# The ends of two convolutions written out, and a feed-forward moved between the counts of a selection

**Trace summary.** The page is one execution under the profiler, slowest core; times in us unless marked ns, Lnnn a source line. Parts: engine busy times, 40 slices in busy tenths (PEclk is TensorE's granted clock), DMA queues, the critical chain, the costliest instruction groups (busy, mean ns, idle before and its releaser), DMA issues.

```text
span 2207.7 us, 39619 instructions
## 1 busy us (share of the span) xinstructions
PE 1693.9 (77%) x7203; PEld 1361.6 (62%) x7204; DVE 1149.4 (52%) x4020; ACT 371.0 (17%) x938; POOL 1511.5 (68%) x1588
## 2 busy tenths in 40 slices
PE   0277777777767766767679999989998999988881
PEld 0165556555545554555468888878777777777660
DVE  5654445444444343333356666666565555555446
ACT  2300000000000000000112222222222222222230
POOL 1377777777777777777577777777777777777500
PEclk9998899888888888887899999999999999999995
DMA  6633333333333333333233333333333333333203
GB/s 193 183 111 109 110 111 109 109 112 111 108 112 112 111 109 110 112 110 109 81 106 104 103 104 102 103 104 105 104 103 104 105 104 103 103 104 105 76 0 116
DMA packets 109339, 236.70 MB, mean 107 GB/s; under 512 B 28862, under 2 KB 58683, under 8 KB 109310
## 3 DMA queue, kind: packets, MB, share of 16 engines
q0 software_dynamic: 75392, 205.62, 31.9%
q1 hardware_dynamic: 19048, 19.22, 2.7%
q10 hardware_dynamic: 14870, 11.58, 1.6%
HBM read 216.94 MB, written 19.38 MB: 107 GB/s over the span
## 4 chain that ended last, share of the span: by engine, by line
POOL 44%; PE 25%; issue 18%; DVE 5%; DMA 4%; DVEq 2%; ACTq 1%; ACT 0%; POOLq 0%
POOL ring L283 44%; PE ps_agg L489 13%; PE ps_dn L583 4%; PE ps_up L590 4%; DMA ring<-conv_rows,idx 2%; DMA ring<-normed_rows,idx 2%; DVE S L768 1%; ACTq L305 1%; DVE xs L990 1%; PE ps_dn L581 1%; PE ps_o L553 1%; PE ps_o L621 1%; DMA acc<-in_dst 1%; DVE acc L776 0%; DVE ring L699 0%
## 5 line engine op out<-in xcount | busy, mean ns | idle before, releaser
L489 PE MATMUL ps_agg<-ring,S 128*128 x3136 | 869.7, 426 | 342.7 <-DMA ring<-normed_rows,idx 162.1
L489 PEld LDWEIGHTS ps_agg<-ring,S 128*128 128x128 f32 x3136 | 643.7, 212 | 511.0 <-issue 416.6
L283 POOL DMA_INDIRECT ring<-normed_rows,idx x784 | 752.0, 959 | 282.8 <-issue 234.1
L283 POOL DMA_INDIRECT ring<-conv_rows,idx x784 | 752.9, 960 | 256.2 <-issue 231.6
L776 DVE TENSOR_TENSOR acc<-acc,ps_agg x490 | 206.5, 421 | 651.3 <-PE ps_agg L489 601.1
L768 DVE TENSOR_SCALAR S<-iota,dstc,wc 128x128 f32<-128x128 int16 x1584 | 448.5, 363 | 153.9 <-issue 124.2
L489 PE MATMUL ps_agg<-ring,S_more 128*128 x768 | 192.2, 395 | 19.8 <-DVE S_more L768 18.1
L583 PE MATMUL ps_dn<-fw2s,hT 128*128 128x256 f32 x864 | 206.2, 393 | 0.0
L590 PE MATMUL ps_up<-xnT,fw1s 128*128 128x256 f32 x832 | 190.5, 382 | 1.2 <-ACT hT L400 1.2
L583 PEld LDWEIGHTS ps_dn<-fw2s,hT 128*128 128x128 f32 x864 | 163.4, 194 | 39.6 <-issue 18.6
L489 PEld LDWEIGHTS ps_agg<-ring,S_more 128*128 128x128 f32 x768 | 150.5, 199 | 54.0 <-issue 32.1
(11 more groups left out here) (175 smaller groups left out, 981.9 us busy)
## 6 DMA issues: line engine op xcount, KB each, us to landing
ring<-normed_rows,idx POOLq DMA_INDIRECT x784
ring<-conv_rows,idx POOLq DMA_INDIRECT x784
conv_rows<-rows ACTq DMA_DIRECT2D x50, 128.0 KB
out_rows<-xs SPq DMA_DIRECT2D x6, 896.0 KB
xs<-in_x SPq DMA_DIRECT2D x4, 1280.0 KB, 14.3
normed_rows<-acc SPq DMA_DIRECT2D x4, 1280.0 KB, 5.2
normed_rows<-acc SPq DMA_DIRECT2D x1, 1152.0 KB, 4.8
xs<-in_x SPq DMA_DIRECT2D x1, 1024.0 KB
```

Of the source, the lines that this page charges most:

```text
L283: pool.indirect_dma_start(out=ring[:, slot * TG + t, :], out_offset=None, in_=f_dram if l == 0 else t2_dram, in_offset=bass.IndirectOffset ...
L489: last = nc.tensor.matmul(to, select[:, t, :], moving, start=(t == 0), stop=(t == TG - 1))
```

**Old kernel.**

- median of 3 runs: 2211.76 us (2207.11 to 2212.53)
- the profiled execution, and its span: 2209.72 us, 2207.7 us
- busy PE / DVE / ACT / POOL: 1693.9 / 1149.4 / 371.0 / 1511.5 us
- chain that ended last: POOL gathers (L283): 44% of the span
- the same: PE, and issue: 25%, 18%
- last edge sums of the second convolution begin: 2083.78 us
- first of the 8 rounds' comparisons: 2146.56 us
- first of the 49 additions at the end: 2181.32 us

**Task.**

```python
def gcn(x, W, b):                       # aggregate over the edges
    return segment_sum(w[:, None] * (x @ W)[src], dst) + b
f = layernorm(x)
r = root_idx[0]                         # the one root node; the kernel uses row r of f, then row r of h1
h1 = gcn(f, W1, b1)
h2 = leaky(gcn(leaky(concat(h1, f[r])), W2, b2))
x  = x + leaky(concat(h2, h1[r]) @ Wl + bl)
n  = layernorm(x)
weights = n @ wr + br                   # router: one number per row
sel = the top 3124 rows by weight
y  = gelu(n[sel] @ fw1 + fb1) @ fw2 + fb2          # 256 -> 1024 -> 256
out = x + n;  out[sel] += weights[sel] * y
```

**Change tried.** The loops of both convolutions run NW steps. The one or two windows that are then still under way are finished in straight code, without the steps of windows that do not exist. The last window's feed-forward is 128 columns wide instead of 256. What is left of the feed-forward then (three `down`, two narrow `up`) is cut into eight pieces, and TensorE does one after each round's count product. VectorE starts the selection when the router's column of the last window is kept, and waits for `down_kept` only ahead of the 49 additions. The selection's scratch moves from hT and xn into the ring of gathered rows. In the first convolution the bias product stands ahead of the wait for zT. The output is stored from the last chunk to the first, the padding of acc, xs and wt is smaller, and GpSimd masks one router column rather than all.

```diff
-    A0 = SKEW
+    A0 = 3
-    X0 = SKEW - 1
+    X0 = 0
-        below = hflat[:, 0:CAND * NW].rearrange("p (j w) -> p j w", j=CAND)
-        us, scr, mgt, mtie, mw = (xn[:, i * NW:(i + 1) * NW] for i in range(5))
+        below = rflat[:, 0:CAND * NW].rearrange("p (j w) -> p j w", j=CAND)
+        us, scr, mgt, mtie, mw = (ring[:, 2 * TG + i, 0:NW] for i in range(5))
...
-        OUTCH = [(i, min(i + 7, NW)) for i in range(0, NW, 7)]
+        OUTCH = [(i, min(i + 7, NW)) for i in range(0, NW, 7)][::-1]
...
@@ ScalarE @@
-            rounds((stage_step0, turned_step0, rows_step0, y_step0), 1)
+            rounds((stage_step0, turned_step0, rows_step0, y_step0))
+            rows_step0(NW)
...
-            rounds((stage_step1, y_step1, norm_step1, o_step1), SKEW)
+            rounds((stage_step1, y_step1, norm_step1, o_step1))
+
+            act.wait_ge(xnT_done, NW + 1)
+            nc.scalar.activation(xnT[:, :, P:2 * P], ps_h[:, 0:D].rearrange("p (k n) -> p k n", k=KC), ACT.Copy).then_inc(xnT_ready, 1)
+            keep_ffn(NW)
+            act.wait_ge(up_done, NW + 1)
+            act.wait_ge(down_done, NW + 2)
+            gelu(0)
+            act.wait_ge(ln_ready, NW + 1)
+            nc.scalar.activation(xn[:, :], rows[:, :], ACT.Identity, scale=rinv1, bias=nmr1).then_inc(xn_ready, 1)
+            act.wait_ge(z_ready[1], NW + 1)
+            act.wait_ge(xnT_done, NW + 2)
+            nc.scalar.activation(yT[:, :, :], ps_h[:, 0:D].rearrange("p (k n) -> p k n", k=KC), ACT.Copy).then_inc(xnT_ready, 1)
+            nc.scalar.activation(flat(xs[:, X0:X0 + 1, :]), rows[:, :], ACT.Identity, scale=rstd1, bias=nmr1).then_inc(base_done, 1)
+            act.wait_ge(up_done, NW + 2)
+            gelu(1)
+            keep_ffn(NW + 1)
+            keep_ffn(NW + 2)
+            act.wait_ge(up_done, NW + 3)
+            gelu(0, P)
+            act.wait_ge(up_done, NW + 4)
+            gelu(1, P)
+            keep_ffn(NW + 3)
...
@@ TensorE @@
                 turn_sums(0, s)
-                pe.wait_ge(z_ready[0], s + 1)
+                second_layer(s)
+
+            def second_layer(s):
+
                 pe.wait_ge(o_kept[0], s + 1)
                 nc.tensor.matmul(ps_o[:, 0:D], ones[0:1, :], rootrow[0:1, :], start=True, stop=False)
+                pe.wait_ge(z_ready[0], s + 1)
...
-            rounds(0, (no_step, turn_step0, h_step0, no_step), 1)
+            rounds(0, (no_step, turn_step0, h_step0, no_step))
+            second_layer(NW)
...
-            rounds(1, (turn_step1, ffn_step_a, conv_step1, ffn_step_b), SKEW)
-
-
-            pe.wait_ge(o_kept[1], NW + SKEW + 1)
-            pe.wait_ge(router_kept, NW + SKEW)
+            rounds(1, (turn_step1, ffn_step_a, conv_step1, ffn_step_b))
+
+            pe.wait_ge(xnT_ready, NW + 1)
+            route(1)
+            pe.wait_ge(gelu_done[1], (NW + 1) // 2)
+            up(0)
+            pe.wait_ge(gelu_done[0], (NW + 1) // 2 + 1)
+            up(1)
+            pe.wait_ge(xn_ready, NW + 1)
+            pe.wait_ge(router_kept, NW + 1)
+            for k in range(KC):
+                last = nc.tensor.transpose(ps_h[:, k * P:(k + 1) * P], xn[:, k * P:(k + 1) * P], ident[:, :])
+            last.then_inc(xnT_done, 1)
+            pe.wait_ge(xnT_ready, NW + 2)
+            route(0, yT)
+
+            def last_down(window, done):
+
+                pe.wait_ge(down_kept, NW + 2 + done)
+                down_part(window, 0, HB)
+                yield
+                down_part(window, HB, HC)
+                yield
+
+            def last_ffn():
+
+                pairs = (NW + 1) // 2
+                pe.wait_ge(gelu_done[0], pairs + 1)
+                pe.wait_ge(gelu_done[1], pairs + 1)
+                yield from last_down(0, 0)
+                yield from last_down(1, 1)
+                up(0, yT, P)
+                yield
+                pe.wait_ge(gelu_done[0], pairs + 2)
+                up(1, yT, P)
+                yield
+                pe.wait_ge(gelu_done[1], pairs + 2)
+                yield from last_down(0, 2)
+
+            pieces = last_ffn()
+            pe.wait_ge(o_kept[1], NW + 1)
+            pe.wait_ge(router_kept, NW + 2)
             pe.wait_ge(count_ready, 1)
             nc.tensor.matmul(ps_o[:, 0:1], ones[:, :], small[:, 0:1], start=True, stop=True).then_inc(count_done, 1)
-            with pe.Fori(0, ROUNDS) as r:
+            for r in range(ROUNDS):
                 pe.wait_ge(count_ready, r + 2)
                 nc.tensor.matmul(ps_o[:, 0:CAND], ones[:, :], counts, start=True, stop=True).then_inc(count_done, 1)
+                next(pieces, None)
+            for _ in pieces:
+                pass
...
@@ VectorE @@
-            V.memset(acc[:, DUMMY + 1:A0 - 1, :], 0.0)
-            V.memset(xs[:, 0:X0, :], 0.0)
+            V.memset(acc[:, DUMMY + 1:A0, :], 0.0)
...
-            rounds(0, (z_step0, no_step, zero_step0, no_step), 1)
+            rounds(0, (z_step0, no_step, zero_step0, no_step))
+            z_step0(NW)
...
-            rounds(1, (x1_step, norm_step, router_step, no_step), SKEW)
+            rounds(1, (x1_step, norm_step, router_step, no_step))
+            x1_step(NW)
+            router_step(NW)
+            norm_rows(NW)
+            router_step(NW + 1)
...
-            dve.wait_ge(xnT_done, NW + SKEW + 1)
-            dve.wait_ge(down_kept, NW + SKEW + 1)
+            dve.wait_ge(router_kept, NW + 2)
```

More of the change, by code:

```diff
@@ L47, in gnn_ffn_kernel @@
     SKEW = 4
-    A0 = SKEW
+    A0 = 3
     NACC = A0 + NW + SKEW
     DUMMY = 0
-    X0 = SKEW - 1
+    X0 = 0
     NX = X0 + NW + 1
-    R0 = SKEW - 2
+    R0 = 0
     CBITS = 6
@@ L135, in gnn_ffn_kernel @@
         small = sb("small", [P, 8])
-        CAND = 15
-        hflat = hT[:, :, :].rearrange("p c n -> p (c n)")
-        below = hflat[:, 0:CAND * NW].rearrange("p (j w) -> p j w", j=CAND)
-        counts, chosen = hflat[:, CAND * NW:CAND * (NW + 1)], hflat[:, CAND * (NW + 1):CAND * (NW + 2)]
-        cand = hflat[:, CAND * (NW + 2):CAND * (NW + 3)].bitcast(i32)
-        bits = hflat[:, CAND * (NW + 3):CAND * (NW + 4)].bitcast(i32)
-        us, scr, mgt, mtie, mw = (xn[:, i * NW:(i + 1) * NW] for i in range(5))
         g_lo = stage[:, 0:NG].bitcast(i32)
@@ L151, in gnn_ffn_kernel @@
         EW = CH * P
+        CAND = 15
+        below = rflat[:, 0:CAND * NW].rearrange("p (j w) -> p j w", j=CAND)
+        counts, chosen = rflat[:, CAND * NW:CAND * (NW + 1)], rflat[:, CAND * (NW + 1):CAND * (NW + 2)]
+        cand = rflat[:, CAND * (NW + 2):CAND * (NW + 3)].bitcast(i32)
+        bits = rflat[:, CAND * (NW + 3):CAND * (NW + 4)].bitcast(i32)
+        us, scr, mgt, mtie, mw = (ring[:, 2 * TG + i, 0:NW] for i in range(5))
         src_rows = rflat[0:CR, 0:EW].bitcast(i32).rearrange("p (c e) -> p c e", c=CH)
@@ L284, in _ @@
                                                 in_offset=bass.IndirectOffsetOnAxis(ap=idx[:, tile:tile + 1], axis=0)).then_inc(landed[slot // QG][q], 16)
-            pool.wait_ge(router_kept, NW + SKEW)
-            nc.gpsimd.affine_select(out=wt[:, R0:R0 + NW], in_=wt[:, R0:R0 + NW], compare_op=ALU.is_ge, fill=LOWEST, base=N - 1,
-                                    pattern=[[-P, NW]], channel_multiplier=-1).then_inc(wt_masked, 1)
+            pool.wait_ge(router_kept, 3)
+            nc.gpsimd.affine_select(out=wt[:, R0 + NW - 1:R0 + NW], in_=wt[:, R0 + NW - 1:R0 + NW], compare_op=ALU.is_ge, fill=LOWEST, base=LAST_ROWS - 1,
+                                    pattern=[[0, 1]], channel_multiplier=-1).then_inc(wt_masked, 1)
+            pool.wait_ge(router_kept, NW + 2)
             link(nc.gpsimd.memset(lower, 1.0))
@@ L352, in _, with rounds @@
             act.wait_ge(edges_kept, 3)
-            def rounds(steps, skew):
-                with act.Fori(0, NW + skew) as s:
+            def rounds(steps):
+                with act.Fori(0, NW) as s:
                     for q in range(QG):
@@ L381, in rows_step0 @@
                 act.wait_ge(o_kept[0], s + 2)
-                act.dma_start(t2_dram[ds(within(act.snap(s * -P + NW * P), NPAD), P), :], rows[:, :]).then_inc(t2_stored, 16)
+                at = (NW - s) * P if isinstance(s, int) else within(act.snap(s * -P + NW * P), NPAD)
+                act.dma_start(t2_dram[ds(at, P), :], rows[:, :]).then_inc(t2_stored, 16)
             def y_step0(s):
@@ L394, in _, with gelu @@
                 act.sem_inc(s, n)
-            rounds((stage_step0, turned_step0, rows_step0, y_step0), 1)
-            def gelu(b):
+            rounds((stage_step0, turned_step0, rows_step0, y_step0))
+            rows_step0(NW)
+            def gelu(b, tokens=2 * P):
                 for c in range(HB):
-                    last = nc.scalar.activation(hT[:, b * HB + c, :], ps_up[:, c, :], ACT.Gelu_apprx_tanh, bias=fb1c[:, b * HB + c:b * HB + c + 1])
+                    last = nc.scalar.activation(hT[:, b * HB + c, 0:tokens], ps_up[:, c, 0:tokens], ACT.Gelu_apprx_tanh, bias=fb1c[:, b * HB + c:b * HB + c + 1])
```

(44 more changed lines are left out.)

**Outcome.** Run time went down by 1.4%.

| | before | after |
|---|---|---|
| median | 2209.6 us (4 runs, 2207.11 to 2212.53) | 2178.38 us (4 runs, 2176.36 to 2178.8) |
| the profiled execution, and its span | 2209.72 us, 2207.7 us | 2178.53 us, 2176.3 us |

The ratio is 0.9856, with a 95% interval of 0.9839 to 0.9873: faster by 31.2 us, where 32.3 were forecast (2179.5 from 2211.76, the median known then). The range held the time.

The account below looks back on a forecast made before the run. The prediction took a chain of waits through TensorE, after the last edge sums, to bound the kernel's end. -31.7 + 1 - 1.1 = -31.8 us, with a little less clearing, gave 2179.5 us, range 2173 to 2187.

Parts of the forecast that it names:

- The start of the selection: After the second convolution's last edge sums: a 2.6 us chain behind the last up, first count 31.7 us earlier.
- Work under the counts: In the selection's rounds: leftover downs and narrow ups fit mostly into TensorE's 3.28 us idle time, net +1 us.
- the first piece: In the selection's first round: leftover feed-forward work may overrun by 1.5 us until work lifts the clock.
- held by weight loads: In the rounds: a half-width up takes about 3.5 us, so two ups lengthen their rounds by some 0.3 us each.
- The full clock: In the selection's later rounds: counts gain up to 0.2 us each.
- The bias product of the first convolution: At the first convolution's end: moving the bias matmul ahead of the wait on zT saves about 1.1 us.
- Its last transfer: At the kernel's end: the output keeps its 49 additions and its final store as before, no change in time.
- little less clearing at the start: At the kernel's start: slightly less clearing, a small saving added to the -31.8 us sum without its own figure.
- The case for slower: In the selection's rounds: pieces at half clock run in series with VectorE, 40 us, giving 2219 us; chance 0.02.

Follow-up runs that it names:

- second set of runs: Changed kernel with loaded edge-group counts masked to six bits, same computation, against the kernel before: 2178.92 us against 2216.21, ratio 0.9836.
- the extra register operation: Mask cutting a loaded count to six bits, once per group of edges, added to the changed kernel without altering the computation: 2178.92 us.

**Why the prediction was right.**

**The main cause.** The kernel became 31 us faster (37 in a second set of runs) for the most part because some 18 us of leftover feed-forward on TensorE (three `down` and two `up` half as wide, some 4.6 and 2.0 us each at the full clock) moved from ahead of the selection to under its rounds, in which TensorE otherwise waits 3.2 us at a time for VectorE. With this work put back ahead of the selection's first count, and all else as in the changed kernel, the time went from 2178.92 to 2201.61 us, where the kernel before took 2216.21 us beside them: 22.7 of 37.3 us. The removed steps themselves are the smaller part: in the profile of that run the stretch from the last edge sums to the first of the final 49 additions was 7.1 us shorter than before (90.42 against 97.54 us). The run met the lower TensorE clock in three downs, the trace before in one; with 1.69 us taken off for each, which is a subtraction and not a run, the removed steps are worth 10.5 us and the place of the work 20.2.

**The start of the selection: right.** The prediction put the selection's first count 31.7 us earlier, by a chain of the last wide `up`, transposes, copy and route. Measured from the last edge sums, it came 32.45 us earlier (28.71 us behind them instead of 61.16). Some 1.7 us of that is the clock: the trace before has a `down` of 5.41 instead of 3.72 us there, the one after none. In two further executions of the changed steps, which have one each, the count lay 30.40 us behind the sums, 30.8 us earlier than before; like with like, the forecast was 0.9 us too high. The `up` ended 26.59 us behind them, where the row of before gave 26.82; the chain behind it took 2.12 us, the estimate 2.6.

**Work under the counts at +1 us: 0.6 to 1.9 us too high, one term wrong.** From the first comparison to the first addition it took 34.76 us before, and 35.19, 34.12 and 33.88 in the three executions with work under the counts: +0.4 to -0.9 us. That the first piece, met at the lower clock, would overrun by 1.5 us held: its round took 5.27 us instead of 3.81. That the two half-width ups would take 3.5 us each, "held by weight loads", failed: they took 2.03 us. Their 16 weight loads took 1.87 us, against 3.32 for 16 loads of the same size in the full-width `up`. So the load times read beside the wide product were no floor. The ups therefore lengthened no round: TensorE waited 1.45 us for VectorE ahead of the count behind each. The full clock gave most later counts 0.2 us (0.40 us instead of 0.61), as the prediction allowed. That the unmodified changed kernel is the slowest of the three here has two parts: VectorE's pause between two rounds was 0.52 us there and 0.39 in the others, so most rounds took 3.72 us and not 3.59; and its last round met the lower clock again, so that the count behind the eighth came after 2.84 us and not 2.33. Why the pause differs is open.

**The bias product of the first convolution: right.** Moving it ahead of the wait for zT was put at 1.1 us. The time from the end of zT to the product that reads it went from 1.31 to 0.05 us, and was 1.20 with the order alone put back in that stretch: 1.15 to 1.26 us. That the whole stretch from the last staging to the second convolution's first gather shrank by 1.15 us too (12.17 to 11.02) is luck. In the profiled execution its first part, up to zT, took 1.28 us longer, with a granted clock of 0.50 where before it was 0.83 at first, and the product behind zT took 0.95 us less, at the full clock.

**"Its last transfer" kept: wrong.** The prediction took the stores to be as before. Storing the chunks in the reverse order took 1.4 us off the end (24.99 us from the first addition instead of 26.38; 26.35 again with the order alone put back in that stretch). Before, the last thing to land was a transfer of 106 rows at 47 GB/s.

**Why the sum held nonetheless.** The stretches that the change touches gave 34.5 us (32.37 + 1.15 + 1.39 - 0.43), 2.7 more than the 31.8 forecast. The two long gather-bound stretches took 3.1 us of it in the profiled execution. Nothing shows that to be a cost of the change: in six executions they came out short and long with the old steps as with the new (the one in the second convolution took 993.93 and 997.77 us with the old steps, 994.03 to 998.10 with the new). In the second set of runs the medians lie 37.3 us apart, while the touched stretches gave 34.6 us in its traces. So the total agrees to 1.1 us partly by chance. The "little less clearing at the start", some half a us of the forecast, no run shows: it lies in a stretch that differs by up to 2.8 us between executions. The smaller padding, the single masked router column and the moved scratch were not tried alone.

**The case for slower: it did not occur.** It had the pieces running at the half clock and in series with the rounds. From the second round's count to the seventh's the granted clock was 1.00, and only the first piece held up a count: its round took 5.27 us, no later one over 3.73. Even in series, ahead of the selection, the pieces and their waits cost 22.7 us and not 40.

**What to carry to other kernels.**

Where one engine ends a kernel in short turns with another, look in the rows for its idle time per turn, and cut work that nobody needs yet into pieces of that length; here eight waits of 3.2 us took up some 18 us of real products, which was worth at least about twice what removing the useless steps brought. Ask of a tail what its next stage truly reads: the selection needed 49 router columns, and waited for every down-projection. Let the store of an incomplete window (here 106 rows at 47 GB/s) go while other work is still running, and not last. And read a small part at the two instructions that it lies between: a stretch of 12 us around it can agree with a forecast by luck, as the clock moved parts of it by 1 us either way.

**What the runs showed of the hardware.**

- A product of 16 records with 128 columns takes 2.03 us and its weight loads 1.87; with 256 columns 3.72 and 3.32. So the time of a weight load read beside a wide product was no bound for a narrow one.
- Behind the end of the gathers single `down`s took 5.41 us instead of 3.72 in the midst of work, in five of the six traces. The place repeats with the program: the third `down` behind the last edge sums in both executions of the old steps, the first in all three of the changed steps with the extra register operation (two more in the one with the feed-forward first), none in the changed kernel without it, whose clock fell in a half `down` of the seventh round instead (0.73 from 2142 to 2146 us). In the trace before, the granted clock beside it was 0.66 (2113 to 2118 us), and 1.00 in the stretches ahead. Other `down`s behind the same short waits took 3.72 us, and what sets it off was not tried. It moves a stretch of 30 us by 1.7 us; with it taken off, three executions of the changed steps agree within 0.01 us (30.41, 30.42, 30.42).
- 106 KB from 106 partitions were stored at 47 GB/s with a tenth of the DMA engines busy; the chunk ahead of it moved at 326 to 356 GB/s.
